# ScalarE's copies of turned blocks four tiles later, later weights prepared while the second attention fills, value buffers cleared by ScalarE

## The chip, the core and the metric

One core of a Trainium2 chip runs the whole program. The metric is the device time of one execution in microseconds. Five engines run beside each other, each with its own queue: TensorE (PE; its weight loads are listed as PEld), VectorE (DVE), ScalarE (ACT), GpSimd (POOL) and SyncE (SP), which mostly issues DMAs. They meet only at semaphores.

## What is computed

Two transformer layers over x, 16 x 256 x 128 floats: 4,096 tokens of width 128, held as 32 token tiles of 128.

```python
xn = _layernorm(x)
x = x + _L0_attn_ref(xn, Wq, Wk, Wv, Wo) + _L0_ffn_ref(xn, keys, w1, b1, w2, b2, rw, rb)
xn = _layernorm(x)
x = x + _L1_attn_ref(xn, W_qkv, b_qkv, ..., W_out, b_out) + _L1_ffn_ref(xn, w_gate, w_up, w_down)
```

- `_L0_attn_ref`: 16 heads of width 8, a window of 16 neighbours, softmax.
- `_L0_ffn_ref`: a mixture of 16 experts. Each token goes to its four nearest; an expert is gelu(x w1 + b1) w2 + b2 with 512 hidden values.
- `_L1_attn_ref`: causal attention of 16 heads over the last 64 tokens, queries and keys normalised per head.
- `_L1_ffn_ref`: a gated product of width 352; weights and activations are rounded to an 8-level grid with one scale per block of 16 (quantised).

## The kernel before

**Layer 0** (`layer0`) runs up to 445 us. Tokens are routed, and POOL scatters each token's row to the slots of its four experts in DRAM (`slot_x`). These slots form 144 tiles of 128 rows, each of one expert. The tile loop `for j in range(NS)` runs over them. For tile j, PE makes the first product of tile j + 3 (`up_ahead`, line 584, `LEAD` is 3) and then the second product of tile j (`down_product`, line 595). Before each odd tile it turns the next two input tiles (`turn_in`, line 572), for which ScalarE must have emptied the bank. ScalarE goes through the same j in its own loop: gelu (line 738), copy of turned inputs (line 723), load of the next w1, copy of the outputs (line 746). Since gelu(j) only needs the first product of j, ScalarE runs up to three tiles ahead of PE's second product. Queues are in order on each engine, as written.

Beside this VectorE computes the windowed attention in eight blocks: `scores(n)` (lines 946 to 980), then `values(n)` (lines 990 to 1004). Between them stands an exponential of ScalarE (`exponential(n)`, line 697), which the loop calls at the tiles `EXP_AT`; it needs another table than gelu, so tables are loaded before and after. The finished block must be turned by PE (`turn_att`, line 550, at the tiles `ATT_AT`) and copied by ScalarE (`keep_att`, line 716, at the same j). The routing weights are turned likewise at tile 33 (`turn_dense`, `keep_dense`), masks at tile 141. Behind the loop PE turns the later weights, makes the bias products (`bias_out`, line 557) and the output products (`project_out`, line 563) in two halves, and VectorE adds them to X (line 1042).

VectorE, when its attention is through, prepares constants for layer 1 (lines 1015 to 1030), quantises the last feed-forward's weights (`quantize`, ten steps over 768 and 352 values a partition) and adds the output row (line 1036). POOL clears the five value buffers `V1` (line 441) and then gathers the first expert outputs (line 448). A barrier ends the phase.

**Layer 1's attention** (`attention1`, from 448.95 us) works in software-pipelined cycles, i from -8 to 33. Cycles -8 to -1 fill the pipeline: in cycle i VectorE adds the four gathered expert rows to token tile i + 9 (line 1395) and normalises tile i + 8, PE turns and projects, ScalarE copies; the first scores (`query_scores(0)`, lines 1168 and 1175) are made in cycle -1, into banks 0 to 3, and VectorE takes their maximum (line 1361). POOL gathers for block b of two tiles (`gather(b)`, line 1141), eight DMAs each, one after the other. Then `ffn2` follows.

## Time and profile before

| | us |
|---|---|
| median of three runs | 919.0 |
| lowest and highest | 917.83 and 919.29 |
| the profiled execution | 919.23 |
| its span, first to last instruction | 917.5 |
| layer 0 ends (last addition) | 445.08 |
| layer 1's attention begins | 448.95 |

| engine | busy, us | share of the span |
|---|---|---|
| PE | 749.6 | 82% |
| DVE | 770.6 | 84% |
| ACT | 536.4 | 58% |
| POOL | 345.7 | 38% |

A page of the profile gives busy time by engine, the span in 40 slices, and groups of instructions by line with the idle time ahead of them and what released it. The same trace can be read in order of time, engine by engine. "Releaser" is the instruction whose end let the waiting one go. The granted clock of PE is a share of its full 2.4 GHz.

### The profile page before, as it was taken

Reading aid. Unit: us, or ns where it says so; the run is one execution under the profiler, and the core shown is the slowest. Engines: PE = TensorE matmul, PEld = TensorE weight load, DVE = VectorE, ACT = ScalarE, POOL = GpSimd, SP = SyncE. Lnnn points to the kernel's source line nnn. Section 1 sums busy time; section 2 is a strip of 40 time slices with the busy share of each in tenths; the row PEclk is TensorE's granted clock in tenths of the full one; section 3 lists DMA queues with packets and bytes.
Section 4 is the critical chain, followed back from the end, with each engine's and each line's share of the span. In section 5 each row is a group of like instructions: output and inputs, shape, how many; then the busy total and the mean of one; then the engine's idle time right before and its main releaser. Section 6 shows DMA issues by size and latency. Waiting matters only on the chain. (4 is left out here: it accounts for less than half of the span.)

```text
span 917.5 us, 27821 instructions
## 1 busy us (share of the span) xinstructions
PE 749.6 (82%) x9152; PEld 610.3 (67%) x9153; DVE 770.6 (84%) x1368; ACT 536.4 (58%) x1605; POOL 345.7 (38%) x355
## 2 busy tenths in 40 slices
PE   3997899779879777998447999999999974766675
PEld 3876899779879777987324666666666542555454
DVE  6779999999999996774567998999997546999996
ACT  4265776576767656775144767777777632443442
POOL 4048888888883000021577775454000000000000
PEclk9998999989899998998758999999999997999998
DMA  8905687567667494663111121111000000000000
GB/s 304 396 31 157 190 249 222 159 177 217 207 185 223 142 255 119 192 180 101 41 53 50 52 52 41 26 41 35 4 3 4 2 3 0 13 17 13 18 11 24
DMA packets 90556, 96.52 MB, mean 105 GB/s; under 512 B 12658, under 2 KB 63538, under 8 KB 90418
## 3 DMA queue, kind: packets, MB, share of 16 engines
q1 hardware_dynamic: 62354, 41.77, 15.0%
q10 hardware_dynamic: 19872, 36.18, 13.6%
q0 software_dynamic: 8192, 16.79, 6.0%
q8 instruction: 78, 1.28, 0.6%
q14 instruction: 60, 0.49, 0.2%
HBM read 65.34 MB, written 29.36 MB: 103 GB/s over the span
## 5 line engine op out<-in xcount | busy, mean ns | idle before, releaser
L413 POOL DMA_INDIRECT slot_x<-X,slot x128 | 189.9, 1483 | 77.2 <-DVEq L884 38.3
L738 ACT ACTIVATE z_hid<-banks,z_b1T 128x128 f32<-128x128 f32 x576 | 165.3, 375 | 31.9 <-PE banks L584 18.4
L595 PE MATMUL banks<-z_w2T,z_hid 128*128 x1152 | 161.2, 285 | 13.4 <-ACT z_hid L738 12.3
L584 PE MATMUL banks<-z_xT,z_w1s 128*128 128x128 f32 x1152 | 161.9, 287 | 0.0
L595 PEld LDWEIGHTS banks<-z_w2T,z_hid 128*128 128x128 f32 x1152 | 147.7, 201 | 15.5 <-issue 15.3
L584 PEld LDWEIGHTS banks<-z_xT,z_w1s 128*128 128x128 f32 x1152 | 150.1, 204 | 0.0
L1141 POOL DMA_INDIRECT Q<-slot_y,slot x120 | 114.0, 950 | 39.8 <-issue 34.0
L1361 DVE TENSOR_REDUCE a_mx<-banks 128x4 f32<-128x512 f32 x128 | 79.4, 682 | 27.6 <-PE banks L1175 26.5
L1314 ACT ACTIVATE a_PT<-banks 128x512 f32<-128x512 f32 x128 | 66.1, 602 | 21.6 <-PE banks L1195 21.5
L572 PE MATMUL banks<-ident,z_xin 128*128 128x128 f32 x144 | 30.2, 294 | 36.2 <-ACT z_xT L723 23.5
L1306 ACT ACTIVATE a_ln<-a_mv,a_eps 128x33 f32<-128x33 f32 x36 | 11.6, 323 | 77.2 <-DVEq L1426 77.2
L1395 DVE SCALAR_TENSOR_TENSOR X<-Q,topw,X 128x128 f32<-128x128 f32 x128 | 45.7, 357 | 10.8 <-DMA Q<-slot_y,slot 8.3
L1696 PE MATMUL banks<-K,f_xqT 128*128 128x352 f32 x128 | 45.2, 499 | 10.6 <-DVE f_hid L1617 10.1
L990 DVE TENSOR_TENSOR XN<-z_S,V 128x2048 f32<-128x2048 f32 x16 | 35.9, 2287 | 17.9 <-ACT z_S L697 17.9
L1328 ACT ACTIVATE a_QT<-banks,K 128x128 f32<-128x128 f32 x128 | 50.5, 532 | 0.0
L572 PEld LDWEIGHTS banks<-ident,z_xin 128*128 128x128 f32 x144 | 18.0, 149 | 39.9 <-issue 28.8
L1148 POOL TENSOR_TENSOR X<-X,K 128x128 f32<-128x128 f32 x32 | 14.9, 478 | 77.7 <-DVE XN L1445 77.5
L746 ACT COPY z_yo<-banks 128x256 f32<-128x256 f32 x72 | 27.2, 378 | 28.6 <-issue 25.1
L1696 PEld LDWEIGHTS banks<-K,f_xqT 128*128 128x128 f32 x128 | 25.1, 207 | 25.0 <-issue 15.0
L1642 ACT ACTIVATE f_cst<-f_cst,f_less 128x960 f32<-128x960 f32 (+2 forms) x17 | 17.8, 1049 | 39.6 <-DVE f_cst L1597 39.6
L1168 PE MATMUL banks<-K,identb 128*128 128x512 bf16 x128 | 38.2, 397 | 2.1 <-ACT a_PT L1314 0.3
L946 DVE TENSOR_TENSOR XN<-Q,K 128x4096 f32<-128x4096 f32 x9 | 39.8, 4422 | 0.0
(274 smaller groups left out, 1643.8 us busy)
## 6 DMA issues: line engine op xcount, KB each, us to landing
z_w1s<-in_w1T ACTq DMA_DIRECT2D x138, 256.0 KB
slot_x<-z_yo SPq DMA_DIRECT2D x18, 512.0 KB, 8.4
z_xin<-slot_x SPq DMA_DIRECT2D x144, 64.0 KB
slot_y<-z_yo SPq DMA_DIRECT2D x144, 64.0 KB
z_w2T<-in_w2T SPq DMA_DIRECT2D x4, 1024.0 KB, 13.5
XN<-in_L_attn_x SPq DMA_DIRECT2D x4, 512.0 KB, 5.9
slot_x<-X,slot POOLq DMA_INDIRECT x128
X<-in_L_attn_x SPq DMA_DIRECT2D x4, 512.0 KB, 7.4
```

Of the source, the lines that this page charges most:

```text
L413: nc.gpsimd.indirect_dma_start(out=slot_x, out_offset=bass.IndirectOffsetOnAxis(ap=slot[:, t, k:k + 1].bitcast(U32), axis=0), in_=X[:, t], ...
L572: last = nc.tensor.transpose(PA[:, 2, n * P:(n + 1) * P], xin[:, (2 * u + n) % 8], ident[:])
L584: last = nc.tensor.matmul(PA[:, UP[j % len(UP)], f * P:(f + 1) * P], w1s[:, j % NWB, f * P:(f + 1) * P], xT[:, j // 2 % 3, (j % 2) * P:(j ...
L595: last = nc.tensor.matmul(PA[:, 3 + u % 2, (j % 2) * D:(j % 2 + 1) * D], hid[:, j % NHID, f * P:(f + 1) * P], w2T[:, bass.ds(e, 1), f * D: ...
L738: last = nc.scalar.activation(hid[:, j % NHID, f * P:(f + 1) * P], PA[:, UP[j % len(UP)], f * P:(f + 1) * P], ACT.Gelu, bias=b1T[:, bass.d ...
L946: return made.mark(nc.vector.tensor_tensor(prod[b].rearrange("p (q w d) -> p q w d", q=2, w=W), bc(Q[:, q0:q0 + 2].unsqueeze(2), [P, 2, W, ...
L1141: nc.gpsimd.indirect_dma_start(out=rows[b % 4][t][k][:], out_offset=None, in_=slot_y, in_offset=bass.IndirectOffsetOnAxis(ap=slot[:, 2 * b ...
L1314: nc.scalar.activation(PT[x % 2][:, g].rearrange("p r q -> p (r q)"), PA[:, g], ACT.Exp).then_inc(exp_done, 1)
L1328: nc.scalar.activation(QT[x % 4][:, r], qkTp[:, 0:P], ACT.Identity, bias=const.bq4[:, r:r + 1], scale=const.gq4[:, r:r + 1])
L1361: nc.vector.tensor_reduce(mx[x % 2][:, R * g:R * g + R], PA[:, g].rearrange("p (r k) -> p r k", r=R), AX.X, ALU.max).then_inc(max_done, 1)
L1395: ins = nc.vector.scalar_tensor_tensor(out=X[:, x], in0=rows[b % 4][t][k][:], scalar=topw[:, x, k:k + 1], in1=X[:, x], op0=ALU.mult, op1=A ...
L1696: last = nc.tensor.matmul(PA[:, 1 + 2 * t + n, 0:I], xqT[i % 3][:, t], wT[:, n, 0:I], start=True, stop=True)
```

## The change

1. `BACK = LEAD + 1`: ScalarE makes its copies of turned blocks four tiles behind the tile at which PE turns them, `keep_att`, `keep_dense` and the masks alike. Before, both stood at the same j.
2. New places: `ATT_AT`, `EXP_AT` and `DENSE_AT` (now two tiles); the masks go to tile 133. No copy shares a tile with an exponential. The last block is turned behind the loop, behind the first bias products.
3. The constants, the quantising of the last weights, their turning and copying, and the output row leave layer 0. In `attention1` the constants come first; two quantising steps hang on each of cycles -8 to -4 of VectorE, PE turns the weights in cycle -3, ScalarE copies them in cycle -2. `query_scores(0)` waits for these copies (`f_kept`), since both use banks 0 to 2. The work tiles of the quantising are allocated anew.
4. The value buffers are cleared by ScalarE at the end of layer 0, by two copies of a broadcast zero column (4,608 and 3,072 words a partition), and no more by POOL.
5. SP issues the later weights' loads among the last stores (behind the store of tile 134), no more ahead of them.

```diff
-    DENSE_AT = 33
-    ATT_AT = (35, 41, 58, 76, 94, 112, 130, 138)
-    PREP_AT = 141
-    EXP_AT = (6, 23, 41, 59, 77, 95, 112, 124)
+    BACK = LEAD + 1
+    DENSE_AT = (33, 38)
+    ATT_AT = (43, 48, 64, 84, 103, 122, 139)
+    MASK_AT = 133
+    EXP_AT = (6, 22, 40, 58, 77, 95, 113, 128)
...
@@ layer0, sync
             for i in range(NS - BEHIND, NS):
                 store_y(i, got.pop(i))
+                if i == NS - 10:
+                    load_later()
...
@@ layer0, gpsimd
-            pool.wait_ge(att_ready, NQ)
-            for v in V1:
-                nc.gpsimd.memset(v, 0.0).then_inc(v_clear, 1)
-            pool.wait_ge(v_clear, len(V1))
...
@@ layer0, tensor
             pe.wait_ge(y_ready, NPAIR)
-            pe.wait_ge(f_ready, AHEAD + 2)
-            for n in range(2):
-                for k in range(IC):
-                    nc.tensor.transpose(PA[:, n, k * P:(k + 1) * P], g_in[:, n, k], ident[:])
...
-            last.then_inc(f_turned, 1)
             bias_out(0)
+            for n in range(len(ATT_AT), NQ):
+                turn_att(n)
+            pe.wait_ge(attT_kept, NQ)
             for a in range(4):
                 project_out(0, a)
-            pe.wait_ge(row_kept, 1)
-            pe.wait_ge(f_kept, AHEAD + 4)
             bias_out(1)
...
@@ layer0, scalar
-                if j == DENSE_AT:
-                    keep_dense()
-                if j in ATT_AT:
-                    keep_att(ATT_AT.index(j))
+                if j - BACK in DENSE_AT:
+                    keep_dense(DENSE_AT.index(j - BACK))
+                if j - BACK in ATT_AT:
+                    keep_att(ATT_AT.index(j - BACK))
                 if j in EXP_AT:
                     exponential(EXP_AT.index(j))
...
+            for n in range(NQ):
+                if n >= len(ATT_AT) or ATT_AT[n] + BACK >= NS:
+                    keep_att(n)
+            act.wait_ge(none_ready, 1)
+            act.wait_ge(att_ready, NQ)
+            for region, n in zip(cleared, (3, 2)):
+                words = region.at
+                nc.scalar.copy(region.flat[:, 0:words], bc(none[:], [P, words])).then_inc(v_clear, 1)
...
@@ attention1, tensor
             def query_scores(x):
                 t, b = x % 2, x // 2
                 wait(pe, qk_kept, x + 1)
+                if x == 0:
+                    pe.wait_ge(f_kept, 4)
...
+                if i == WEIGHTS_TURN:
+                    turn_weights()
...
@@ attention1, scalar
+                if i == WEIGHTS_TURN + 1:
+                    keep_weights()
...
@@ attention1, vector
+                if i == -7:
+                    dve.wait_ge(row_made, 1)
+                    nc.vector.tensor_tensor(const.out_row[:], bout[:], PA[:, 7, 0:D], ALU.add).then_inc(row_kept, 1)
+                if i in WEIGHT_STEPS:
+                    for n in WEIGHT_STEPS[i]:
+                        weight_step(n)
+
+            def weight_step(n):
+                gv, dv = g_in.rearrange("p n c (b s) -> p (n c b) s", s=16), d_in.rearrange("p (b s) -> p b s", s=16)
+                if n > 0:
+                    dve.wait_ge(f_own, 2 * n)
+                for v, at in ((gv, slice(0, N1)), (dv, slice(N1, N1 + N2))):
+                    step = quantize_step(nc, n, v, v, *[w[:, at] for w in fq])
+                    step.then_inc(f_own if n < QUANTIZE_OWN else f_ready, 1)
...
+WEIGHT_STEPS = {-8: (0, 1), -7: (2, 3), -6: (4, 5), -5: (6, 7), -4: (8, 9)}
+WEIGHTS_TURN = -3
```

**ScalarE around an attention block and an exponential.** First the queue before, at tile 112. `z_yo` are expert outputs, `z_attT` the turned attention block, `z_S` the scores, `z_hid` gelu's output.

```order
L746 COPY z_yo<-banks 128x256
L716 COPY z_attT<-banks 128x128x4
L697 ACT_TABLE_LOAD
L697 ACTIVATE z_S<-z_S 128x1024
L738 ISA
L738 ACT_TABLE_LOAD
L738 ACTIVATE z_hid<-banks,z_b1T 128x128
```

Of the change, the same engine where the same block is copied, at tile 126:

```order
L716 ISA x2
L737 REGISTER_ALU
L737 ISA
L737 DMA z_w1s<-in_w1T 128x512
L733 COPY z_yo<-banks 128x256
L703 COPY z_attT<-banks 128x128x4
L725 ISA
L725 ACTIVATE z_hid<-banks,z_b1T 128x128
```

and where the same exponential stands, at tile 113:

```order
L737 DMA z_w1s<-in_w1T 128x512
L685 ACT_TABLE_LOAD
L685 ACTIVATE z_S<-z_S 128x1024
L725 ISA
L725 ACT_TABLE_LOAD
L725 ACTIVATE z_hid<-banks,z_b1T 128x128
```

The copy and the exponential, neighbours before, now stand thirteen tiles apart; the copy that stands nearest ahead of this exponential is at tile 107.

**PE behind the last expert tile.** Before: `K` holds the later weights (lines 634, 637), then the routing weights of the bias products (line 557).

```order
L595 MATMUL banks<-z_w2T,z_hid 128x128
L634 MATMUL banks<-ident,K 128x128 x6
L637 MATMUL banks<-ident,K 128x128 x2
L637 MATMUL banks<-ident,K 96x128
L557 MATMUL banks<-K 128x128 x16
L563 MATMUL banks<-z_woT,z_attT 128x128 x16
L557 MATMUL banks<-K 128x128 x16
L563 MATMUL banks<-z_woT,z_attT 128x128 x16
```

Of the change:

```order
L593 MATMUL banks<-z_w2T,z_hid 128x128
L555 MATMUL banks<-K 128x128 x16
L548 MATMUL banks<-ident,Q 128x128 x4
L561 MATMUL banks<-z_woT,z_attT 128x128 x16
L555 MATMUL banks<-K 128x128 x16
L561 MATMUL banks<-z_woT,z_attT 128x128 x16
```

The nine weight turns are gone from here and the last attention block's turn stands between the first bias and the first output products.

**VectorE in cycle -6 of the filling**, where no quantising stood before (`a_rs`, `a_ra` hold the deviations, `Q` the gathered rows):

```order
L1395 SCALAR_TENSOR_TENSOR X<-Q,topw,X 128x128
L1445 TENSOR_SCALAR XN<-X,a_mv,a_rs 128x128
L1395 SCALAR_TENSOR_TENSOR X<-Q,topw,X 128x128
L1420 BN_STATS a_stats<-X 128x6
L1422 BN_AGGR a_mv<-a_stats 128x2
```

Of the change:

```order
L1402 SCALAR_TENSOR_TENSOR X<-Q,topw,X 128x128
L1452 TENSOR_SCALAR XN<-X,a_mv,a_rs 128x128
L1402 SCALAR_TENSOR_TENSOR X<-Q,topw,X 128x128
L1546 TENSOR_TENSOR a_fq_grid<-K,a_fq_inv 128x768
L1546 TENSOR_TENSOR a_fq_grid<-K,a_fq_inv 128x352
L1548 TENSOR_SCALAR a_fq_cst<-a_fq_grid 128x768
L1548 TENSOR_SCALAR a_fq_cst<-a_fq_grid 128x352
L1427 BN_STATS a_stats<-X 128x6
L1429 BN_AGGR a_mv<-a_stats 128x2
```

Two quantising steps, four instructions, now stand between the last addition of one cycle and the statistics of the next.

## Rows read from the trace of the kernel before

**Rows 1.** Stretch of tiles 33 to 143: us, busy by engine, clock, DMA.

```profile
160.70:431.10 270.40, 229.25 (x1885) 225.07 (x1883) 240.01 (x121) 182.40 (x579) 110.91 (x84) 0.93 0.62 182
```

**Rows 2.** Groups by line in that stretch, PE: busy, mean ns, idle before, releasers.

```profile
L572 PE MATMUL banks<-ident,z_xin 128*128 128x128 f32 x104 | 21.6, 292 | 28.6 <-ACT z_xT L723 22.4 <-DMA z_xin<-slot_x 6.2
```

**Rows 3.** Order of time, PE near tile 124: start, us, line, idle.

```profile
383.73 1.06 PE L584 MATMUL banks<-z_xT,z_w1s 128*128 128x128 f32 x8
...
387.52 1.06 PE L584 MATMUL banks<-z_xT,z_w1s 128*128 128x128 f32 x8
...
390.55 1.15 PE L595 MATMUL banks<-z_w2T,z_hid 128*128 x8 [0.18 <-ACT z_hid L738]
392.01 0.41 PE L572 MATMUL banks<-ident,z_xin 128*128 128x128 f32 x2 [0.30 <-ACT z_xT L723]
```

**Rows 4.** Order of time, PE at tiles 58 and 59.

```profile
225.83 0.60 PE L550 MATMUL banks<-ident,Q 128*128 128x128 f32 x4
...
228.33 1.15 PE L595 MATMUL banks<-z_w2T,z_hid 128*128 x8 [1.00 <-ACT z_hid L738]
233.60 0.66 PE L572 MATMUL banks<-ident,z_xin 128*128 128x128 f32 x2 [4.12 <-ACT z_xT L723]
```

**Rows 5.** Order of time, ACT at tiles 58 and 59.

```profile
226.47 0.59 ACT L716 COPY z_attT<-banks 128x512 f32<-128x512 f32 x1 [4.45 <-PE banks L550]
...
229.68 1.06 ACT L697 ACTIVATE z_S<-z_S 128x1024 f32<-128x1024 f32 x1
```

**Rows 6.** Order of time, ACT at tile 124.

```profile
385.51 1.28 ACT L697 ACT_TABLE_LOAD   x1
...
389.18 0.88 ACT L738 ACTIVATE z_hid<-banks,z_b1T 128x128 f32<-128x128 f32 x3
```

**Rows 7.** Line 697, the exponentials: who waited for them, us and times.

```profile
  DVE XN L990: 17.9, 5
```

**Rows 8.** Order of time, DVE: end of the windowed attention.

```profile
361.87 4.49 DVE L990 TENSOR_TENSOR XN<-z_S,V 128x2048 f32<-128x2048 f32 x2 [7.68 <-ACT z_S L697]
...
387.90 4.49 DVE L990 TENSOR_TENSOR XN<-z_S,V 128x2048 f32<-128x2048 f32 x2 [6.09 <-ACT z_S L697]
...
407.14 0.69 DVE L1004 TENSOR_TENSOR Q<-K,z_rden 128x512 f32<-128x512 f32 x1
```

**Rows 9.** Page, part 2: busy tenths of POOL in 40 slices of 22.9 us.

```profile
POOL 4048888888883000021577775454000000000000
```

**Rows 10.** Order of time, PE: bias products behind the last expert tile.

```profile
433.86 1.85 PE L557 MATMUL banks<-K 32*128 32x128 f32 x32
```

**Rows 11.** Order of time, DVE: constants, quantising, row, last addition.

```profile
415.87 0.23 DVE L1018 COPY K<-K 128x128 f32<-128x128 f32 x1 [7.71 <-DMA K<-in_bv_col]
...
421.03 1.38 DVE L1500 TENSOR_REDUCE XN<-K 128x48 f32<-128x768 f32 x2 [2.93 <-DMA K<-in_L_ffn_w_down]
...
429.92 0.28 DVE L1036 TENSOR_TENSOR K<-K,banks 128x128 f32<-128x128 f32 x1
...
444.39 0.69 DVE L1042 TENSOR_TENSOR X<-X,banks 128x512 f32<-128x512 f32 x1 [0.21 <-PE banks L563]
```

**Rows 12.** Order of time, POOL: last of the first eight gathers.

```profile
443.27 0.95 POOL L448 DMA_INDIRECT Q<-slot_y,slot  x1 [0.30 <-issue]
```

**Rows 13.** Groups by line, DVE, 448.9 to 484.5 us: the gathered rows' additions.

```profile
L1395 DVE SCALAR_TENSOR_TENSOR X<-Q,topw,X 128x128 f32<-128x128 f32 x32 | 11.3, 353 | 9.1 <-DMA Q<-slot_y,slot 8.3
```

**Rows 14.** Order of time, PE: first scores of the second attention.

```profile
481.36 1.90 PE L1168 MATMUL banks<-K,identb 128*128 128x512 bf16 x4
```

**Rows 15.** Order of time, DVE: the first two maxima.

```profile
484.47 2.48 DVE L1361 TENSOR_REDUCE a_mx<-banks 128x4 f32<-128x512 f32 x4 [0.96 <-PE banks L1175]
...
494.59 2.48 DVE L1361 TENSOR_REDUCE a_mx<-banks 128x4 f32<-128x512 f32 x4 [2.65 <-PE banks L1175]
```

**Rows 16.** Order of time, POOL: a scatter of rows.

```profile
70.47 4.02 POOL L413 DMA_INDIRECT slot_x<-X,slot  x1 [0.30 <-issue]
```

**Rows 17.** Order of time, DVE beside that scatter.

```profile
69.24 4.42 DVE L946 TENSOR_TENSOR XN<-Q,K 128x4096 f32<-128x4096 f32 x1
```

187 lines of the change are left out of this document (92 added, 95 removed).

## The prediction

> **What bounds the kernel now.** I read the table of stretches first, then idle time by line, then the order of time around single events, and the same on each engine in turn. The program has a first layer (to 445.1 us), a barrier, the second attention (from 448.95) and the last feed-forward. The change touches only the first layer behind tile 32 and the first nine cycles of the attention.
>
> The stretch from tile 33 to the end of the expert tiles lasts 270.4 us, PE busy for 229.25 of it [rows 1]: 41.1 us idle, and the clock granted is 0.93. Most of the idle time stands at the turns of gathered tiles and is released by ScalarE, 22.4 us there; 6.2 us is a DMA [rows 2]. Undisturbed, two tiles take 387.52 - 383.73 = 3.79 us, 1.895 each [rows 3].
>
> What an event costs shows at tile 58. PE turns a block of attention results at 225.83 and only then can ScalarE copy it at 226.47, after a wait of 4.45 us [rows 4, 5]. ScalarE works three tiles ahead of PE's second product; this wait spends that whole lead. PE stands 1.00 us. Then the exponential (table in, 1.06 us of work, table back) falls right behind, and PE stands another 4.12 us [rows 4, 5]. Where an exponential stands alone, at tile 124, it takes ScalarE 389.18 - 385.51 = 3.67 us and PE stands 0.18 + 0.30 = 0.48 us [rows 3, 6]: the lead covers it.
>
> VectorE runs the windowed attention beside this. It lost 17.9 us to exponentials that came late [rows 7], 7.68 of it at 361.87, and its last result is ready at 407.14 + 0.69 = 407.83 [rows 8]. The end of the layer hangs on both chains.
>
> **Term 1, the tile loop.** The copies move four tiles back, so the block is always turned when ScalarE comes to it: waits like the 4.45 us, one in each of eight copies, go, and with them PE's stalls. The exponentials are now apart from the copies. PE's floor from 160.7: 110 tiles x 1.895 = 208.5; two dense turns and seven attention turns at 0.45, and the masks, 4.4; the DMA wait of 6.2 stays (the reload of X is issued at the same tile), with an estimated 1.7 for the half clock behind it, 7.9; six exponentials at 0.48 [rows 3] or, if the lead is a little short, 0.75, 2.9 to 4.5. Sum 223.7 to 225.3: the loop ends at 384.4 to 386.0 instead of 431.1. About 35 us of this is idle time (41.1 - 6.2), the rest half clock after each stop (1.2 instead of 2.4 GHz).
>
> Would a shorter loop make ScalarE wait for scores? VectorE without waits: its scores 7 are ready at 361.87 - 7.68 = 354.2, less the 4.1 us lost before (17.9 - 7.68 - 6.09), 350.1 [rows 7, 8]. ScalarE comes to tile 128 when PE is at 125, some 18 tiles before the end: 350 to 351. A tie, at most a fraction of a us. The earlier ones have 7 us and more in hand. The loop's rows are scattered by POOL, which is through in the thirteenth of forty slices, by 298 us at the latest [rows 9]; full tiles come up one by one as it goes, so a loop that gains its 46 us bit by bit up to 385 finds them there.
>
> **Term 2, VectorE's floor.** With every exponential on time, its results end at 407.83 - 17.9 = 389.9 [rows 7, 8]. PE is ready earlier: 385.2, plus 0.8 for the last y copy and 1.85 for the bias products [rows 10], 387.9. So VectorE's chain takes over as the bound, by 1.3 to 2.9 us; this is why the loop's 46 us are not all gained. What was on VectorE behind the attention (constants, quantising, 415.87 to 430.2 [rows 11]) hid beside the loop; at the old place it would now be bare.
>
> **Term 3, the tail.** The last turn now stands behind the bias products. From 389.9: turn to end of copy 1.23 us (225.83 to 226.47 + 0.59 [rows 4, 5]) and 0.3 of handing over, 391.5. From the end of the bias products, about 435.7, to the last addition's end at 444.39 + 0.69 took 9.4 us [rows 10, 11], so the layer ends at 400.9, against 445.08: 44.2 us gained. The nine weight turns ahead of the bias products leave this path too, within that number. Some PE idle time before 389.9 may bring half clock: 0 to 3 us; I take 0.6, nearer to none, since PE stops only 1.3 to 2.9 us there, less than at tile 59.
> Beside it: POOL's eight gathers at 0.95 + 0.30 [rows 12] wait for the last turn (390.7) and end at 400.7; ScalarE clears 7,680 words a partition. The exponential's 1,024 words took 1.06 us [rows 5], so 7.5 to 8 us, from 391.3 to 399. Both just hide. POOL's memsets were off the path, and their going gains nothing.
>
> **Term 4, the attention's filling.** VectorE gets 2.4 us of constants ahead of its first addition (2.24 from 415.87, and the mask reduction), then the ten quantising steps of 8.9 us in all (421.03 to 429.92), 0.28 for the row [rows 11], and about 1.1 us since steps of one cycle now wait for each other: 12.7 us in cycles -8 to -4. What hides them is the wait for gathered rows, 8.3 us in six cycles [rows 13], paced by POOL. Five of the six lie before the step that decides, 6.9 us; 5.8 us stay. Then the first scores, which started at 481.36 [rows 14], must now wait until the turned weights have left three banks: ScalarE's four copies of at most 0.59 us [rows 5], behind the rest of its cycle. 1.2 to 3.4 us; I take 2.0. The first maximum had waited for PE at 484.47 [rows 15], so all of it passes on: 7.8 us later, bounds 5 and 11. Later cycles are full on VectorE and give nothing back.
>
> The Trainium skill's page "ScalarE: Activation LUTs", What ACT_TABLE_LOAD costs, puts a drain of about 1.38 us behind each 1.28 us table switch. With two switches an exponential would hold ScalarE 2.8 us longer, six of them 16.5 us on PE, and the loop would end near 402, the kernel near 897. The trace speaks against it: load, work and load back fill the 3.67 us [rows 5, 6] with 1.28 + 1.06 + 1.28, and no drain is seen. I go by the row.
>
> **Sum.** The profiled execution took 919.2 us (span 917.5 and 1.7 around it), 0.2 over the median of 919.0. 919.2 - 44.2 + 0.6 + 7.8 = 883.4; I say 883.5.
>
> **Rivals.**
> A. The exponentials still stall PE, because the lead is not whole where they now stand (a copy of 0.59 us two to nine tiles before each). If each of six costs 2.3 us with its half clock instead of 0.6, the loop ends at 396 and PE is the bound: 396 + 2.65, turn and copy 1.5, then 9.4: 409.7. Total 919.2 - 35.4 + 7.8 = 891.6. For it: PE's 4.12 us at tile 59 [rows 4]. Against: tile 124 stood only twelve tiles behind a heavy event and cost 0.48.
> B. Filling costs more: VectorE's long operations hold up POOL's gathers. A scatter on POOL took 4.02 us instead of its usual 0.97 while VectorE ran a 4.42 us product of two SBUF tiles [rows 16, 17]. The quantising steps (1.4 us pairs, four of them, and 1.9 us of scalar ones) now run while POOL issues gathers. Up to 7.5 us of delay, against 4.3 that VectorE is late anyway: 3 more, 886.5. The skill's page "SBUF — State Buffer", Who interferes with whom, has VectorE work with two SBUF inputs blocking GpSimd's SBUF reads; the trace agrees with 4.02 against 0.97.
> C. ScalarE's clearing takes twice my estimate (such a copy of a broadcast column is not in the trace): 391.3 + 15.5 = 406.8 becomes the layer's end, 5.9 later: 889.
> D. Slower: the attention's cycles shift against each other, so that VectorE waits for PE in every one, as once for 2.65 us at 494.59 [rows 15]. Its place is the 34 cycles behind the filling; from 36/34 = 1.06 us more per cycle the kernel is slower than before, at 2.65 each it would be 973. Against: nothing of those cycles is edited.
> That the change does not do what it says would be ScalarE waiting for scores at tiles 113 and 128 instead of for turns. VectorE's own chain bounds it at 389.9, so it is inside the forecast.
>
> **Chances.** Forecast 0.65 (own range 880 to 887), A 0.17, B 0.10, C 0.05, D 0.03. The range takes in the forecast, B and C and reaches A: 879 to 892. About 0.2% is what a measurement can tell from no change. Faster 0.96, same 0.01, slower 0.03.
>
> **What would show it.** The loop ends at 384 to 387; ScalarE's wait in the eight copies is near 0 except for the last; VectorE's wait for exponentials is under 1 us, its last result near 390; layer end near 401; POOL and ScalarE idle before the barrier; then the first maximum about 43.5 us after the second attention's first memset, where 35.5 lie now. A loop end behind 388 speaks for A, gathers longer than 0.95 us in the filling for B, ScalarE last at the barrier for C. I would be wrong altogether if VectorE's operations in the windowed attention became slower beside a denser tile loop.

## The result and the profile after

| | median, us | lowest to highest | runs |
|---|---|---|---|
| before | 918.46 | 917.83 to 919.29 | 4 |
| after | 887.52 | 886.32 to 889.97 | 4 |

The ratio is 0.9666, 95% interval 0.9643 to 0.9689: 3.3% faster. The prediction said 883.5, range 879 to 892. The profiled execution took 887.24 us (span 885.5). It is 3.7 us longer than forecast, and the study is largely about these.

I cut both traces at the same events. "Fill" is from the start of the second attention to its first maximum, "steady" from there to the last maximum, "drain" to the first quantising of the last feed-forward, "ffn" to its last quantised value, "end" to the end of the span.

| us | loop ends | layer 0 ends | attention starts | fill | steady | drain | ffn | end | span |
|---|---|---|---|---|---|---|---|---|---|
| before | 431.12 | 445.08 | 448.95 | 35.52 | 255.83 | 18.15 | 152.21 | 6.84 | 917.5 |
| after | 388.04 | 400.95 | 405.41 | 42.82 | 254.27 | 20.26 | 153.51 | 9.23 | 885.5 |
| predicted | 384.4 to 386.0 | 400.9 | | about 43.5 | as before | as before | as before | as before | |

The start of the attention gained 43.5 us and the filling gave back 7.3: both as forecast. Steady cycles gained 1.6, which lies within what this unedited stretch varies by from trace to trace (253.2 to 256.4 us in the changed kernels without late quantising steps, in the table of the experiments). Drain, ffn and end, which nobody had edited, lost 2.1 + 1.3 + 2.4 = 5.8.

**The tile loop** (against [rows 1, 2]). The table of stretches: us, busy PE, PEld, DVE, ACT, POOL, clock, DMA share, GB/s:

```profile
160.70:388.00 227.30, 214.62 (x1876) 211.44 (x1873) 226.44 (x90) 178.38 (x568) 110.11 (x79) 0.98 0.74 217
```

And the group of turns in the tile loop, PE, by lines (busy, mean ns | idle before):

```profile
L570 PE MATMUL banks<-ident,z_xin 128*128 128x128 f32 x104 | 20.5, 280 | 11.6 <-DMA z_xin<-slot_x 7.2 <-ACT z_xT L710 4.0 <-issue 0.3
```

270.4 us have become 227.3, the clock granted 0.98 instead of 0.93, and 28.6 us of waiting at the turns 11.6. Of these 7.2 is waiting for gathered tiles, 6.9 of it in one piece at 313.86 us, beside the reload of X. PE's busy time in the stretch fell by 14.6 us and its idle time by 28.5. What is left of an exponential shows at tile 58 (against [rows 4, 5]). PE in order of time:

```profile
213.39 1.15 PE L593 MATMUL banks<-z_w2T,z_hid 128*128 x8 [0.39 <-ACT z_hid L725]
215.13 0.41 PE L570 MATMUL banks<-ident,z_xin 128*128 128x128 f32 x2 [0.58 <-ACT z_xT L710]
```

ACT at the same tile, from the first table load to the next gelu:

```profile
208.35 1.28 ACT L685 ACT_TABLE_LOAD   x1
...
212.02 1.14 ACT L725 ACTIVATE z_hid<-banks,z_b1T 128x128 f32<-128x128 f32 x4
```

5.12 us of standing have become 0.97. ScalarE is away for 212.02 - 208.35 = 3.67 us, as before. The Trainium skill's page "ScalarE: Activation LUTs", What ACT_TABLE_LOAD costs, has a drain behind each switch; again load, work and load fill the 3.67 us, and none is seen.

**The tail** (against [rows 8, 10 to 12]). PE in order of time, from the last tile's second product:

```profile
383.90 4.13 PE L593 MATMUL banks<-z_w2T,z_hid 128*128 x32
388.59 1.18 PE L555 MATMUL banks<-K 32*128 32x128 f32 x32 [0.55 <-ACT z_yo L733]
390.18 0.66 PE L548 MATMUL banks<-ident,Q 128*128 128x128 f32 x4 [0.42 <-DVE Q L995]
391.51 3.84 PE L561 MATMUL banks<-z_woT,z_attT 128*128 128x128 f32 x32 [0.68 <-ACT z_attT L703]
```

DVE: last result of the windowed attention, last addition, start of the next phase:

```profile
389.43 0.69 DVE L995 TENSOR_TENSOR Q<-K,z_rden 128x512 f32<-128x512 f32 x1
...
400.26 0.69 DVE L1010 TENSOR_TENSOR X<-X,banks 128x512 f32<-128x512 f32 x1 [0.20 <-PE banks L561]
405.41 0.19 DVE L1499 MEMSET a_mst<- 128x64 uint32 x2 [4.46 <-PEq L1108]
```

POOL: the first and the last of the eight gathers:

```profile
391.43 0.98 POOL L445 DMA_INDIRECT Q<-slot_y,slot  x1 [31.54 <-PE banks L548]
...
400.27 0.95 POOL L445 DMA_INDIRECT Q<-slot_y,slot  x1 [0.30 <-issue]
```

ACT: the two clearing copies:

```profile
391.36 4.03 ACT L770 COPY V<-z_none 128x4608 f32<-128x4608 f32 x1
395.29 2.75 ACT L770 COPY XT<-z_none 128x3072 f32<-128x3072 f32 x1
```

VectorE's result (389.43 + 0.69 = 390.12) holds PE up for 0.42 us and takes over as the bound, as forecast. POOL's gathers end at 401.22, behind VectorE's 400.95, and ScalarE clears in 6.7 us, until 398.04. The next phase begins 4.46 us behind VectorE's last addition, where it was 3.87, and 4.2 us behind POOL's last gather, where it was 4.7. In experiment 2 below, where POOL had long finished, it begins 2.10 us behind the last addition. By these distances POOL's last gather is what the next phase waits for, and it was already so in the kernel before. The prediction followed VectorE's last addition; both chains moved by nearly the same, the addition by 44.1 us and the last gather by 43.0.

**The filling** (against [rows 12 to 15]). PE, the first scores:

```profile
444.37 1.87 PE L1148 MATMUL banks<-K,identb 128*128 128x512 bf16 x4 [2.67 <-ACT K L1353]
```

ACT, the last copy of turned weights:

```profile
443.92 0.30 ACT L1353 COPY K<-banks 96x128 f32<-96x128 f32 x1
```

DVE, the first two maxima:

```profile
448.23 2.48 DVE L1368 TENSOR_REDUCE a_mx<-banks 128x4 f32<-128x512 f32 x4 [5.08 <-PE banks L1155]
...
458.03 2.48 DVE L1368 TENSOR_REDUCE a_mx<-banks 128x4 f32<-128x512 f32 x4 [3.11 <-PE banks L1155]
```

POOL, the three gathers of the filling that took longest:

```profile
421.42 1.52 POOL L1117 DMA_INDIRECT Q<-slot_y,slot  x1 [0.30 <-issue]
...
427.11 1.67 POOL L1117 DMA_INDIRECT Q<-slot_y,slot  x1 [0.30 <-issue]
...
432.85 1.42 POOL L1117 DMA_INDIRECT Q<-slot_y,slot  x1 [0.30 <-issue]
```

The first scores stand 2.67 us behind ScalarE's last copy of a weight, as the change made them. VectorE, with nothing else to do, waits 5.08 us for them. Its waits for gathered rows, 8.3 us before [rows 13], are gone: all are hidden. Three gathers took 1.52, 1.67 and 1.42 us instead of 0.95; VectorE's quantising of two SBUF tiles ran at these times (420.73, 427.00, 432.06). The Trainium skill's page "SBUF — State Buffer", Who interferes with whom, says that VectorE and GpSimd share a pair of ports to SBUF. The trace agrees with that, by 1.42 to 1.67 us against 0.95, but VectorE never waited for these rows.

**The end.** The stretches behind the steady attention (drain, ffn, end), columns as above, of the kernel before:

```profile
740.30:758.40 18.10, 11.68 (x312) 8.23 (x311) 6.96 (x16) 5.16 (x12) 0.00 (x0) 1.00 0.01 3
758.40:910.70 152.30, 100.77 (x490) 74.48 (x490) 134.79 (x212) 58.53 (x141) 0.00 (x0) 0.88 0.04 13
910.70:917.50 6.80, 2.90 (x22) 2.48 (x22) 0.00 (x0) 1.35 (x5) 0.00 (x0) 0.93 0.13 39
```

And of the kernel after:

```profile
702.50:722.70 20.20, 13.31 (x312) 9.37 (x311) 6.96 (x16) 5.15 (x12) 0.00 (x0) 0.92 0.01 3
722.70:876.30 153.60, 100.51 (x490) 73.60 (x490) 134.84 (x212) 58.41 (x141) 0.00 (x0) 0.88 0.04 13
876.30:885.50 9.20, 5.30 (x22) 4.60 (x22) 0.00 (x0) 1.34 (x5) 0.00 (x0) 0.50 0.08 23
```

Counts and VectorE's busy time are the same; the clock is not. In the drain it is 0.92 for 1.00, in the last stretch 0.50 for 0.93, and PE is busy 1.6 and 2.4 us longer. The last two turnings of quantised values, PE in order of time, before:

```profile
903.65 1.54 PE L1722 MATMUL banks<-ident,f_q 128*128 128x128 f32 x6 [3.46 <-DVE f_q L1611]
...
910.72 0.88 PE L1722 MATMUL banks<-ident,f_q 128*128 128x128 f32 x6 [1.06 <-DVE f_q L1611]
```

And after:

```profile
869.26 1.04 PE L1743 MATMUL banks<-ident,f_q 128*128 128x128 f32 x6 [3.46 <-DVE f_q L1632]
...
876.33 1.54 PE L1743 MATMUL banks<-ident,f_q 128*128 128x128 f32 x6 [1.56 <-DVE f_q L1632]
```

PE had stood 3.46 us in both, and is at 1.2 GHz behind it (before at once, after from the next instructions on). For the last block, behind a wait of 1.06 us, the clock is back in the trace before: six turns in 0.88 us. In the trace after, behind 1.56 us, it is not: 1.54.

### The profile page after: what moved, and what is told of

Same layout as the page of the kernel before. It is cut to its first block and busy times, and to the rows that moved or that the text cites. A ratio compares the mean times of both kernels' runs of the same rounds, so it can differ in the third digit from the quotient of the medians.

```text
span 885.5 us, 27816 instructions
## 1 busy us (share of the span) xinstructions
PE 738.8 (83%) x9152; PEld 598.9 (68%) x9153; DVE 768.6 (87%) x1369; ACT 541.6 (61%) x1607; POOL 347.1 (39%) x350
## 3 DMA queue, kind: packets, MB, share of 16 engines
q8 instruction: 78, 1.28, 0.6%
## 5 line engine op out<-in xcount | busy, mean ns | idle before, releaser
L593 PE MATMUL banks<-z_w2T,z_hid 128*128 x1152 | 154.1, 278 | 3.5 <-ACT z_hid L725 3.4
L582 PE MATMUL banks<-z_xT,z_w1s 128*128 128x128 f32 x1152 | 155.4, 279 | 0.0
L593 PEld LDWEIGHTS banks<-z_w2T,z_hid 128*128 128x128 f32 x1152 | 140.6, 193 | 5.5 <-issue 4.8
L582 PEld LDWEIGHTS banks<-z_xT,z_w1s 128*128 128x128 f32 x1152 | 143.4, 196 | 0.1
L1117 POOL DMA_INDIRECT Q<-slot_y,slot x120 | 116.6, 972 | 39.2 <-issue 34.0
L1303 ACT ACTIVATE a_ln<-a_mv,a_eps 128x33 f32<-128x33 f32 x36 | 11.6, 323 | 83.6 <-DVEq L1433 83.6
L1155 PE MATMUL banks<-a_KT,a_QT 32*64 32x128 f32 x2048 | 40.5, 283 | 0.0
L1230 PE MATMUL banks<-K,a_xT 128*128 128x384 f32 x64 | 31.3, 575 | 10.3 <-issue 7.0
```

The source lines that it names most:

```text
L582: last = nc.tensor.matmul(PA[:, UP[j % len(UP)], f * P:(f + 1) * P], w1s[:, j % NWB, f * P:(f + 1) * P], xT[:, j // 2 % 3, (j % 2) * P:(j ...
L593: last = nc.tensor.matmul(PA[:, 3 + u % 2, (j % 2) * D:(j % 2 + 1) * D], hid[:, j % NHID, f * P:(f + 1) * P], w2T[:, bass.ds(e, 1), f * D: ...
L1117: nc.gpsimd.indirect_dma_start(out=rows[b % 4][t][k][:], out_offset=None, in_=slot_y, in_offset=bass.IndirectOffsetOnAxis(ap=slot[:, 2 * b ...
L1155: last = nc.tensor.matmul(PA[q0:q0 + QW, g, r * P:(r + 1) * P], QT[x % 4][at, r, q0:q0 + QW], KT[b % 3][at, w0:w0 + P], start=False, stop= ...
```

## Experiments

Each kernel is the changed one with the edit shown, unless said otherwise. All ran beside the kernel before, whose medians in the sets of runs were 920.7 to 922.7, 2 to 4 us above its 918.46 in the result. A total is compared with the 887.36 of experiment 1. The segments of all profiled runs stand in a table at the end of this section.

**1. The changed kernel again.**

> The changed kernel once more, so that the others of this call have it on the same chip. Its trace says what a single profiled execution leaves open: its first maximum of the second attention stood 36.2 us ahead of that of the kernel before, its end only 32.0 us. Theory 1 (TensorE's clock happens to fall at other places in the drain of the attention, in the opening of the last feed-forward and in its last block, 2.1 + 1.3 + 2.4 us): the steady stretches have the same length as in the first profile within 0.3 us, and the last block (from the last quantised value to the end of the span) is again 8 to 9 us where the granted clock is 0.5, or 6 us where it is 1.0; a total of 886 to 890. Theory 2 (something that the change does costs 4 us late in the program, whatever the clock): the clock may differ but the end stays 4 us later than the first maximum promises.

887.36 us (884.84 to 889.16), ratio 0.9634, so 33.6 us under the kernel before in the same set (920.91), where the result had 30.9. The last block is 9.24 us again, the drain 20.26, the ffn 153.45: theory 1's lengths. So the long last block was no accident of the first trace. The loop ended at 386.57, 1.5 us earlier, layer 0 at 402.52, 1.6 us later, and the attention started at 405.07. PE:

```profile
390.13 0.66 PE L548 MATMUL banks<-ident,Q 128*128 128x128 f32 x4 [1.83 <-DVE Q L995]
391.46 5.46 PE L561 MATMUL banks<-z_woT,z_attT 128*128 128x128 f32 x32 [0.68 <-ACT z_attT L703]
```

PE waits 1.83 us for VectorE instead of 0.42, and the 32 products behind take 5.46 us instead of 3.84. VectorE's last addition comes later and the attention still starts earlier, as POOL sets the start.

**2. The loop's part of the change alone**, on the kernel before.

```diff
-    ATT_AT = (35, 41, 58, 76, 94, 112, 130, 138)
-    EXP_AT = (6, 23, 41, 59, 77, 95, 112, 124)
+    ATT_AT = (43, 48, 64, 84, 103, 122, 139)
+    EXP_AT = (6, 22, 40, 58, 77, 95, 113, 128)
...
+                if j - BACK in ATT_AT:
+                    keep_att(ATT_AT.index(j - BACK))
```

> The kernel before with only the tile loop of the change: the new tiles for turns, copies (four tiles later), exponentials and masks, the later loads three tiles earlier in the queue; centring, quantising and turning of the later weights stay on VectorE and TensorE behind the windowed attention, the clearing on GpSimd. Theory A (VectorE's last result at 390 is the bound of layer 0, and what stood behind it is now bare): 390.1 + 2.4 of constants + 9.1 of quantising = 401.6, then the 14.9 us that before lay between the last quantising step (430.2) and the end of layer 0 (445.1): layer 0 ends at 416 to 417, the second attention starts at 420 to 421, its first maximum comes 35.5 us later, and the total is 8 us over the changed kernel: 894 to 897. Theory B (the second half of the change only moves work from one hidden place to another): the total is within 2 us of the changed kernel, 886 to 890, with layer 0 ending near 409.

895.33 us (894.04 to 896.37): theory A by the total, though layer 0 ends at 419.01, 2 us behind its 416 to 417, and 18.1 us later than in the changed kernel. The fill is 6.4 us shorter. Once the loop is short, parts 3 and 4 of the change together, VectorE's work moved and the clearing on ScalarE, are worth 8 us. DVE, in order of time:

```profile
390.83 2.60 DVE L1028 COPY K<-K 128x128 f32<-128x128 f32 x1
...
410.84 1.51 DVE L1052 TENSOR_TENSOR X<-X,banks 128x512 f32<-128x512 f32 x2 [5.64 <-PE banks L569]
...
421.10 0.19 DVE L1488 MEMSET a_mst<- 128x64 uint32 x2 [2.10 <-PEq L1142]
```

VectorE waits 5.64 us for products that stand behind the turned weights. The last line is the start of the next phase, 2.10 us behind VectorE's last addition; POOL's last gather had ended at 408.3. The copy at 390.83 takes 2.60 us. In the changed kernel it takes 0.19, with GpSimd idle; here GpSimd's clearing began at 390.65. With it the constants took 4.9 us instead of the theory's 2.4, which is about what layer 0 ended too late.

**3. Copies at the tile of their turn.**

```diff
-    BACK = LEAD + 1
+    BACK = 0
```

> The changed kernel with ScalarE's copy of each turned block back at the tile of its turn (nine copies and the masks; the turns and exponentials stay at their new tiles, the last block's copy moves too). Theory A (the late copies carry the gain in the loop): every copy makes ScalarE wait about 4.4 us for TensorE, TensorE then stands 1 us and runs at half clock for a while, 1.5 to 2 us for each of nine: the tile loop ends 13 to 18 us later than 388, at 401 to 406, and the total is 11 to 16 us more, 898 to 904. Theory B (the gain came from keeping exponentials away from copies, and a copy alone is covered by the lead of three tiles): the loop ends below 392 and the total is within 3 us of the changed kernel.

911.18 us (907.41 to 913.87), 23.8 more, loop end 411.77. Theory B falls; A has the sign, but 23.7 us of loop is more than its 13 to 18, and the total is more than its 898 to 904. ACT at one copy:

```profile
203.81 0.59 ACT L703 COPY z_attT<-banks 128x512 f32<-128x512 f32 x1 [4.20 <-PE banks L548]
```

PE behind it, and behind the next exponential but one:

```profile
205.67 1.15 PE L593 MATMUL banks<-z_w2T,z_hid 128*128 x8 [1.01 <-ACT z_hid L725]
207.15 0.41 PE L570 MATMUL banks<-ident,z_xin 128*128 128x128 f32 x2 [0.33 <-ACT z_xT L710]
...
267.38 0.41 PE L570 MATMUL banks<-ident,z_xin 128*128 128x128 f32 x2 [1.57 <-ACT z_xT L710]
```

A copy waits 4.20 us for its turn, and PE then stands 1.01 + 0.33. The nine copies and the masks cost 1.3 to 2.1 us each, 16.9 in all, A's size. What A had not: six exponentials now stand 10.6 us at PE (1.57 at 267.38) instead of 5.0, because the lead spent on a copy is not regained before the next exponential, and PE is busy 6.8 us longer for the same work, at a lower clock behind the stops. The reload's wait is 4.6 shorter. So the late copies carry 23.7 of the loop's 43.1 us, a quarter of it through the exponentials. The other 19.4 came with the new places, which keep copies and exponentials apart; no run has the old places with late copies.

**4. Copies at the tiles of exponentials**, still four tiles behind their turns.

```diff
-    ATT_AT = (43, 48, 64, 84, 103, 122, 139)
+    ATT_AT = (43, 54, 73, 91, 109, 124, 139)
```

> The changed kernel with five turns moved (from tiles 48, 64, 84, 103, 122 to 54, 73, 91, 109, 124), so that ScalarE makes the five copies at the tiles of exponentials 3 to 7 (58, 77, 95, 113, 128); every copy still comes four tiles behind its turn. Theory A (only the wait for the turn ate the lead; a copy of 0.59 us more beside an exponential costs its own time at most, and half clock for a moment): 0.6 to 1.2 us for each of five, the loop ends 3 to 6 us later, at 391 to 394, the total is 1 to 4 us more. Theory B (the nearness of copy and exponential itself made the stall of 4.1 us at tile 59 of the kernel before): 3 to 4 us for each, the loop ends at 403 or later, and the total is 13 us more or worse.

893.35 us (888.82 to 895.87), +6.0, above A's 1 to 4. The loop ended at 394.06, at the edge of A, not at 403: B falls. 2.0 us of it is longer waiting for gathered tiles (9.2 us instead of 7.2), the rest mostly the exponentials (7.6 us of PE's waiting for ScalarE instead of 5.0). The trace is of the slowest execution, 895.87. What A missed is that a later loop end passes on in full. POOL:

```profile
399.05 0.98 POOL L445 DMA_INDIRECT Q<-slot_y,slot  x1 [38.41 <-DMA slot_y<-z_yo]
```

It no longer waits for the last turn, but for the last store of y, and starts 7.6 us later than in the changed kernel; so does the attention.

**5. Weights turned in the last feed-forward.**

```diff
-                if i == WEIGHTS_TURN:
-                    turn_weights()
...
+            for n in range(2):
+                for k in range(IC):
+                    nc.tensor.transpose(PA[:, 5 + n, k * P:(k + 1) * P], g_in[:, n, k], ident[:])
...
             pe.wait_ge(q_ready, 1)
```

> The changed kernel, but the nine turns of the quantised weights and ScalarE's four copies stand at the start of the last feed-forward (other banks), where TensorE waits 9.7 us for VectorE's first quantised values; the first scores of the second attention no longer wait for banks. Theory A (the wait for the three banks is the 2.7 us of the filling that the change added on TensorE's side): the first maximum comes 40 to 41 us after the first memset of the second attention instead of 42.8, nothing is lost in the last feed-forward, the total is 2 to 4 us less, 883.5 to 885.5. Theory B (the first scores come late for another reason, the half clock of TensorE or the projections ahead of them, and the banks wait only lies beside that): under 1 us less.

887.33 us (883.86 to 890.40), no gain in the median, where A had 883.5 to 885.5. The fill is 40.61 us, inside A's 40 to 41. The last feed-forward lost nothing (153.58). But the attention started 2.3 us later than in the changed kernel, at 407.73, which eats it up. POOL's first gather:

```profile
393.62 0.98 POOL L445 DMA_INDIRECT Q<-slot_y,slot  x1 [33.02 <-DMA slot_y<-z_yo]
```

The loop, whose code is that of the changed kernel, ended at 388.80 in this run, and POOL waited for the store. So the total, whose runs spread over 6.5 us, decides nothing here; the size of the term stands by the fill.

**6. Quantising in the last cycles too.**

```diff
-WEIGHT_STEPS = {-8: (0, 1), -7: (2, 3), -6: (4, 5), -5: (6, 7), -4: (8, 9)}
+WEIGHT_STEPS = {22: (0,), 23: (1, 2), 24: (3,), 25: (4,), 26: (5,), 27: (6,), 28: (7,), 29: (8,), 30: (9,)}
```

> As the kernel with the turns in the last feed-forward, and VectorE's ten quantising steps (8.9 us) moved from the filling to cycles 22 to 30 of the second attention, one or two a cycle, where VectorE waits 1.8 to 3.7 us a cycle for TensorE. Theory A (the filling is bound by VectorE and gathers together, and the steps cost it what the waits for gathers did not hide; the last cycles are bound by TensorE alone): the first maximum comes 35.5 + 2.4 = 38 us or less after the first memset, the last cycles keep their 7.9 us, and the total is 6 to 8 us under the changed kernel, 879.5 to 881.5. Theory B (what is taken out of the filling comes back as waits for gathered rows, which were 8.3 us before): 3 us or less beyond the kernel with the turns moved alone, which is 883 or more. Theory C (TensorE's cycles wait for VectorE even in the last cycles): each moved step lengthens its cycle, the total does not fall.

881.77 us (879.83 to 884.30), 5.6 under the changed kernel, 0.3 short of A's range, though the loop, unedited, ended at 389.81 here and the attention started at 407.75. The fill is 36.33 us: 42.8 less 2.2 for the banks less 4.3 for the steps; 0.8 over before is left for the constants. DVE, one of the late steps and the maximum behind it:

```profile
675.31 0.81 DVE L1525 TENSOR_SCALAR a_fq_cst<-a_fq_grid 128x768 int32<-128x768 int32 x2
678.06 2.48 DVE L1345 TENSOR_REDUCE a_mx<-banks 128x4 f32<-128x512 f32 x4 [1.94 <-PE banks L1153]
```

VectorE still waits 1.94 us for PE behind it, so C falls. But the last ten cycles take 82.2 us in the three runs with late steps and 80.0 to 81.0 in the others: some 1.7 us of the 8.9 are not hidden. B has a part too. In the filling VectorE waits five times for gathered rows again, 6.5 us in all, the last of them

```profile
440.10 0.74 DVE L1379 SCALAR_TENSOR_TENSOR X<-Q,topw,X 128x128 f32<-128x128 f32 x2 [1.10 <-DMA Q<-slot_y,slot]
```

The changed kernel has no such wait. So about half of the 8.9 us of steps had stood where VectorE would otherwise have waited, and taking them out gave 4.3.

**7. Empty turns ahead of the last two waits.**

```diff
+                for k in range({ND - 2: 18, ND - 1: 8}.get(i, 0)):
+                    nc.tensor.transpose(PA[:, 0, 0:P], ident[:], ident[:])
                 pe.wait_ge(q_ready, i + 2)
```

> The changed kernel with 18 and 8 turns of the identity into a free bank put ahead of TensorE's last two waits for quantised values (3.46 and 1.56 us); nothing reads them. Theory A (the last block takes 9.2 us instead of 6.8 because TensorE's clock is at half after these waits): the granted clock of the last block is 1.0, it takes 6.8 us, the total is 2 to 2.6 us less, 884.5 to 885.5. Theory B (the clock of the last block does not hang on these waits): 0 to +1 us, with the clock still at 0.5.

891.04 us (887.76 to 892.08), the profiled one 887.76: 3.7 us more in the median, outside both theories, and the end is 9.16 us. PE:

```profile
869.82 0.88 PE L1745 MATMUL banks<-ident,f_q 128*128 128x128 f32 x6 [1.50 <-DVE f_q L1632]
...
873.26 1.04 PE L1732 MATMUL banks<-ident 128*128 128x128 f32 x8
876.90 1.51 PE L1745 MATMUL banks<-ident,f_q 128*128 128x128 f32 x6 [2.59 <-DVE f_q L1632]
```

The first 18 kept 2.4 GHz: the products behind these turns took 0.83 us instead of 1.49. Behind the eight, PE stood 2.59 us, and the last block ran at half. The run settles neither theory: the last block but one had its clock, but VectorE sets when the next begins; the last, behind which nothing waits, had not. Eight were too few. That the timed runs lay at 890.7 to 892.1 has no trace and stays unexplained.

**8. The reload of X spread.**

```diff
-                    for q in range(NCH):
+                if i in range(X_AT, X_AT + 8 * NCH, 8):
+                    q = (i - X_AT) // 8
```

> The changed kernel with the reload of X issued as four transfers at tiles 112, 120, 128 and 136 instead of all four at 112. Theory A (VectorE's chain at 390 bounds layer 0, not the tile loop): TensorE's wait of 6.5 to 7 us for gathered tiles falls under 2 us, the loop ends at 380 to 383, the windowed attention's last result stays at 389.4 to 390.2, TensorE waits for it 5 us longer and may fall to half clock for the tail; the second attention starts within 1.5 us of 405.2 and the total is within 2 us of the changed kernel. Theory B (the loop is the bound): the total is 4 to 6 us less.

885.28 us (883.51 to 888.43). The loop ends at 381.31, 6.7 us earlier, the attention starts 0.6 us later. PE waits 7.42 us for VectorE, and 32 products then take 5.54 us instead of 3.84:

```profile
390.46 1.11 PE L549 MATMUL banks<-ident,Q 128*128 128x128 f32 x4 [7.42 <-DVE Q L996]
392.25 5.54 PE L562 MATMUL banks<-z_woT,z_attT 128*128 128x128 f32 x32 [0.68 <-ACT z_attT L704]
```

Theory A: VectorE's chain is the floor. The 2.1 us less in the median are just at its edge; the profile has 1.6 of them in the drain, as clock.

**9. Clearing on GpSimd again.**

```diff
+            for v in V1:
+                nc.gpsimd.memset(v, 0.0).then_inc(v_clear, 1)
             pool.wait_ge(att_turned, NQ)
```

> The changed kernel with the value buffers cleared by GpSimd again, ahead of its eight gathers (in the kernel before: 4.0 + 2.7 us). Theory A (GpSimd's eight gathers, 391.4 to 401.2, now end last before the barrier, so that whatever stands ahead of them on GpSimd counts in full): GpSimd clears from 390 to 397, the gathers end at 407, the second attention starts 5.4 to 5.9 us later, at 411, and the total is 5 to 6 us more, 892 to 893.5. Theory B (as the prediction had it for the kernel before, the memsets are off the path and their going gains nothing): within 1.5 us of the changed kernel.

894.79 us (892.62 to 895.00), 7.4 more, A's sign and a little over its size. POOL:

```profile
390.59 4.01 POOL L442 MEMSET V<- 128x1536 f32 x3 [30.30 <-DVE Q L993]
...
397.52 0.98 POOL L449 DMA_INDIRECT Q<-slot_y,slot  x1 [0.27 <-POOL XT L442]
```

The gathers start 6.1 us later, and so does the attention (411.55), though the loop ended at 385.29. So part 4 of the change, the clearing by ScalarE, is worth 6 to 7 us beside the others. Experiment 2 had both parts 3 and 4 undone and took 895.33 us: with the clearing left on GpSimd, moving VectorE's work gives nothing that stands out of the noise.

**10. Experiments 6 and 8 together.**

> The kernel with the quantising in cycles 22 to 30 and the turns in the last feed-forward, and the reload of X spread over four tiles as well. Theory A (two independent gains: the first takes 6.5 us from the filling; the second keeps the last store ahead of GpSimd's wait for the last turn, which cost the runs with a loop end of 388.8 and later 2.3 us at the start of the second attention): the attention starts at 405.5 to 406.5 instead of 407.75, its first maximum comes 36.3 us later, the total is 1 to 2.5 us under the kernel with the steps in the drain, 879.3 to 880.8. Theory B (the spread reload gave its 2 us by another arrangement of the clock alone): no difference to the kernel with the steps in the drain, 881.8.

880.95 us (879.87 to 882.75). The attention starts at 406.09 and the fill is 35.74, near A's 36.3; the median is 0.8 under experiment 6, between A and B, and cannot tell them apart. The span is 879.3.

**11. The same with empty turns** (24 in the opening of the last feed-forward, 20 and 26 at its end).

> The kernel with steps in the drain and the spread reload, and turns of the identity into free banks, which nothing reads, in three waits of TensorE in the last feed-forward: 24 behind the turns of the weights in the opening, 20 and 26 ahead of the last two waits for quantised values. In the run with 18 and 8 of them each took 0.12 to 0.13 us, the clock stayed at full through the last block but one, and fell to half in the 2.59 us that were still idle ahead of the last; 26 fill that. Theory A (the half clock there is TensorE's idle time and costs 2.4 us in the last block and about 2 in the opening): the last block takes 6.8 us instead of 9.2, the opening up to 2 us less, and the total is 3 to 4.5 us under the same kernel without them, 875.5 to 877.5. Theory B (keeping the clock up by empty work there only moves the fall elsewhere, or the chip's throttle answers by lowering it in the steady blocks): less than 1 us.

877.42 us (875.88 to 877.62), ratio to before 0.9531, 0.9517 to 0.9546: theory A, 3.5 us less, and the fastest kernel of the study. PE ahead of its last two turnings:

```profile
860.21 0.87 PE L1739 MATMUL banks<-ident,f_q 128*128 128x128 f32 x6 [1.28 <-DVE f_q L1611]
...
863.65 3.00 PE L1726 MATMUL banks<-ident 128*128 128x128 f32 x26
867.28 0.87 PE L1739 MATMUL banks<-ident,f_q 128*128 128x128 f32 x6 [0.63 <-DVE f_q L1611]
```

The granted clock in the page's 40 slices:

```profile
PEclk9998999999999999987579999999999999999999
```

The end is 6.87 us instead of 9.30, the ffn 150.8 instead of 153.8.

**12. Only the empty turns** (42, 20 and 26) in the changed kernel.

> The changed kernel, nothing moved, only with turns of the identity into a free bank, which nothing reads, in the same three waits of TensorE in the last feed-forward (42 in the opening, where no weights are turned, 20 and 26 ahead of the last two waits). Theory A (what the changed kernel lost behind the steady attention against the kernel before, 5.8 us in the two profiles, is mostly the clock after these waits, and has nothing to do with what the change moved): from the first quantising of the last feed-forward to the end of the span 162.7 us become 157.5 to 158.5, and the total is 4 to 5 us under the changed kernel, 882 to 884. Theory B (the gain of the last run came from the turned weights and the empty turns together, or the earlier run with 18 and 8, whose median of 891.0 lay above the changed kernel's, shows that empty turns cost as much as they give): 886 or more.

882.26 us (881.45 to 884.69), 5.1 under the changed kernel: theory A. From the first quantising to the end it takes 152.32 + 6.81 = 159.1 us instead of 162.7, a little short of A's 158.5. In the opening PE still stood 1.43 us behind the 42, and sixteen products took 6.89 us, against 7.36. 1.6 us of the profile's gain is the drain, 18.64, which lies ahead of any empty turn.

| us | loop ends | attention starts | fill | steady | drain | ffn | end | span |
|---|---|---|---|---|---|---|---|---|
| again | 386.57 | 405.07 | 42.87 | 254.61 | 20.26 | 153.45 | 9.24 | 885.5 |
| loop alone | 388.55 | 421.10 | 36.46 | 254.43 | 18.43 | 153.54 | 9.24 | 893.2 |
| copies at turns | 411.77 | 429.48 | 42.53 | 253.15 | 18.64 | 152.65 | 9.25 | 905.7 |
| copies at exponentials | 394.06 | 413.10 | 42.78 | 255.53 | 20.25 | 153.25 | 9.29 | 894.2 |
| turned in ffn | 388.80 | 407.73 | 40.61 | 255.49 | 20.25 | 153.58 | 9.24 | 886.9 |
| steps in drain | 389.81 | 407.75 | 36.33 | 257.51 | 18.61 | 153.14 | 9.26 | 882.6 |
| 18 and 8 empty turns | 387.84 | 405.45 | 43.11 | 254.72 | 20.28 | 153.28 | 9.16 | 886.0 |
| reload spread | 381.31 | 406.00 | 42.83 | 253.60 | 18.64 | 152.86 | 9.27 | 883.2 |
| clearing on GpSimd | 385.29 | 411.55 | 42.98 | 256.41 | 19.69 | 153.40 | 9.27 | 893.3 |
| 6 and 8 | 380.54 | 406.09 | 35.74 | 255.78 | 18.61 | 153.78 | 9.30 | 879.3 |
| 6, 8 and empty turns | 381.21 | 405.72 | 35.49 | 256.63 | 18.62 | 150.77 | 6.87 | 874.1 |
| empty turns alone | 388.01 | 407.15 | 42.04 | 253.44 | 18.64 | 152.32 | 6.81 | 880.4 |

The drain follows the clock in all of them: 19.7 to 20.3 us where 0.91 or 0.92 was granted in it, 18.4 to 18.6 where it was 0.96 to 1.00 (experiments 2, 3, 6, 8, 10, 11 and 12), though its code is the same in all but 6, 10 and 11.

## Why the prediction was right, and where not

- **Term 1, the loop.** The mechanism was right: the copies' waits went, and experiment 3 brings 24 us of loop back. The end was sized 2.0 to 3.6 us too early (388.04; 386.57 in the second trace). PE's busy time was as added up, 214.6 us; its idle time was 12.7 instead of 9.1 to 10.7. The mis-sized parts are the six exponentials, taken at 0.48 to 0.75 us from one tile, and the waits for gathered tiles. The exponentials at tiles 40 to 113 stood 0.71 to 1.05, that at 128 0.75: 5.0 in all, instead of 2.9 to 4.5. The gathered tiles cost 7.2, not 6.2. The sentence that about 35 us of the gain is idle time forgets the exponentials' rest; by the prediction's own terms it was 30 to 32, and 28.5 came. A loop end behind 388 was to speak for rival A, and 388.04 is just there, but A's price of 2.3 us for each exponential is not what happened.
- **Term 2, VectorE's floor.** 390.12 for 389.9, so the loop's late end cost nothing. That was close: PE was ready only 0.42 us earlier, not 1.3 to 2.9, and even that because the bias products took 1.18 us instead of the 1.85 assumed. Its wait for exponentials is 0 instead of 17.9. Experiment 8 shows that the floor holds: 6.7 us of loop gave the start nothing.
- **Term 3, the tail.** Layer 0 ends at 400.95 for 400.9; the 0.6 us added for half clock did not come in this trace, and the 0.6 us by which the attention's start fell further behind the last addition took its place. That POOL's gathers "just hide" failed: by the distances above, in both kernels the start follows POOL's last gather, 4.2 to 4.7 us behind it, and not VectorE's last addition. The step had the wrong chain, and its number came out by luck, as both chains moved alike. Left out is also the last store of y. POOL waits for it as well as for the last turn. With a loop end of 387.85 or 388.04 the turn still came last; with 388.01, 388.80 and 389.81 the store did, for a start at 407.2 to 407.8, and with 394.06 for one at 413.10. "POOL's memsets were off the path, and their going gains nothing" was true of the kernel before; in the new one they would cost 6 us (experiment 9).
- **Term 4, the filling.** 7.3 us for 7.8. Experiments 5 and 6 give its parts: banks 2.2 for 2.0, steps 4.3 and constants 0.8, together 5.1 for 5.8. Rival B's stretched gathers were there, about 2 us in all, but under cover of VectorE's added work.
- **The step that failed by most** is the last one, the sum. The median of 887.52 is inside the range of 879 to 892, but just outside the 880 to 887 that the forecast gave itself. It subtracted the terms from one profiled execution and took everything behind the first maximum as it stood there, "Later cycles [...] give nothing back". Steady cycles gave 1.6 back, and drain, ffn and end took 5.8. By 35.8 us forecast and 32.0 measured, 3.8 are missing: 5.8 - 1.6 - 0.5 (filling) + 0.1 (start). The 2.4 of the end are TensorE's clock in one block. The eleven traces of other kernels without enough empty turns all have 9.2 to 9.3 there, also that of experiment 2, whose code behind layer 0 is that of the kernel before. So the 6.84 us was most likely favourable luck of the one trace from which the sum started; there is no second trace of the kernel before to show it. Its times point the same way: 917.8 to 919.3 in the result's set, medians of 920.7 to 922.7 in the later ones. Experiments 11 and 12 bring it back with turns that compute nothing. The 2.1 of the drain go with the clock as well, but why it is granted 0.92 in some runs and 1.00 in others stays open, as no run edited that. The ffn's 1.3 lies in its opening, whose sixteen first products took 7.36 us instead of 6.16; it went with the empty turns (152.3, and 150.8 with the weights' turns ahead).
- **Rival C** was wrong the other way: ScalarE cleared in 6.7 us, for 7.5 to 8. **Rival D** did not occur: the wait of 2.65 us at the second maximum became 3.11, and the steady part did not grow.

## What to carry to other kernels

Where a copy waits for a turn made at the same step of two engines that keep a lead, put the copy a lead and one later. Look for the next waiter of every gain (here VectorE's floor, then the last store and GpSimd's gathers), since a part of a change may be worth something only beside the others: VectorE's moved work gave nothing measurable while GpSimd still cleared the buffers, and the two together gave 8 us. When a sum starts from one execution, read the clock of its untouched stretches, since a favourable one is not carried over. Work that must be done once belongs where its engine waits for another, not where the pipeline fills: the same ten steps cost 4.3 us in the filling and 1.7 in the last cycles.

## What the runs showed of the hardware beyond that

- ScalarE clears a buffer from a broadcast column as fast as GpSimd's memset: 4.03 + 2.75 us for 4,608 + 3,072 words, against 4.01 + 2.70.
- Empty turns of 128 x 128 took 0.12 to 0.15 us each (26 in 3.00 us, 24 in 3.46). TensorE kept its clock over waits of 1.28 and 0.63 us behind them in experiment 11, and had lost it behind one of 2.59 us in experiment 7.
- VectorE's small operations on SBUF took up to 2.60 us instead of 0.19 beside GpSimd's clearing, in the one trace that has them side by side (experiment 2).
- The next phase began 4.2 to 4.4 us behind GpSimd's last gather in the twelve traces in which that came late, and 4.7 in the kernel before.
- Equal code of the tile loop ended between 385.29 and 389.81 us.
